# Vision tower: token tiles 2 and 3 in rounded terms, V weight differences in halves, V evicted ahead of an exponential, down sums inside the turn, last output tiles redistributed

### Which function is being tuned?

```python
h = einsum('bnf,of->bno', patches, W) + b + pos_emb                 # 1024 tokens x 256, 768 features
h = h + O(softmax(causal(QK / 8)) V) of layernorm(h)                # 16 heads of 64, 16 tokens per image
hq = float_quantize(relu(layernorm(h) @ w1.T + b1), 4, 3)           # 1024 hidden
h = h + float_quantize(hq @ float_quantize(w2, 4, 3).T + float_quantize(b2, 5, 10), 5, 10)
h = h + O(softmax(causal(QK / 8 + alibi)) V) of layernorm(h)
x = layernorm(h)                                                    # then the int8 product
q_lhs = clip(round(x / lhs_scale), -127, 127)                       # lhs_scale per token, absmax / 127
q_rhs = clip(round(rhs / rhs_scale), -127, 127)                     # rhs_scale per column
out = h + (q_lhs @ q_rhs) * lhs_scale * rhs_scale
```

### What was edited?

- Tokens: tiles 2 and 3 are computed like tiles 4 to 7. ScalarE rounds three more chunks of patches, VectorE takes three more differences, and TensorE does 36 products of rounded terms instead of 12 x 2 products in plain float32.
- V weights: of the two V pieces, VectorE first takes the differences of the columns for the first four V banks only (512 of 1024 columns); the other halves come after the statistics of the second half of the tokens, ahead of those of w1. The first V bank of the second column half waits for them.
- Pass 0: ScalarE evicts V bank 6 ahead of the exponential of unit 2 instead of behind it.
- Feed-forward: the turn's first three tiles, then the down sums of tiles 0 and 1, then the turn's fourth tile, then the down sums of tiles 2 and 3. The first down sum waits for the last hidden chunk only ahead of its eighth term.
- End: tile 5 (y index HT + 1) is scaled by ScalarE and finished by GpSimd; tiles 6 and 7 have a product bank each and are scaled and finished by VectorE; VectorE takes the last transposed columns ahead of the scales; the last four stores go in the order 4, 6, 7, 5.

```diff
@@ -358,6 +359,8 @@
...
+        sixth_bank = dslot[D_AT[PASSES - 1, "s", UNITS - 1] % D_RING][:, 1, :]
         block = ctx.enter_context(nc.Block())
...
@@ -375,11 +378,11 @@
...
                 sp.dma_start(out[:, i:i + 2, :], y[:, i:i + 2, :]).then_inc(y_out, 16)
-            for i in range(HT, TILES):
-                if i % 2 == 0:
-                    sp.wait_ge(y_ready, HT + (i - HT) // 2 + 1)
+            for i in (HT, HT + 2, HT + 3, HT + 1):
+                if i < HT + 2:
+                    sp.wait_ge(y_ready, i + 1)
                 else:
-                    sp.wait_ge(y_last, (i - HT) // 2 + 1)
+                    sp.wait_ge(y_last, i - HT - 1)
                 sp.dma_start(out[:, i, :], y[:, i, :]).then_inc(y_out, 16)
...
@@ -474,11 +477,13 @@
...
-            def finish_sixth():
-                pool.wait_ge(sixth_scaled, 1)
-                pool.wait_ge(h_kept, 3)
-                pool.tensor_tensor(y[:, HT + 2, :], y[:, HT + 2, :], h[:, HT + 2, :], ALU.add).then_inc(y_ready, 1)
+            def finish_fifth():
+                pool.wait_ge(fifth_scaled, 1)
+                pool.tensor_tensor(y[:, HT + 1, :], y[:, HT + 1, :], rsb[:, :], ALU.mult).then_inc(y_columns, 1)
+                pool.wait_ge(y_columns, HT + 2)
+                pool.wait_ge(h_kept, 2)
+                pool.tensor_tensor(y[:, HT + 1, :], y[:, HT + 1, :], h[:, HT + 1, :], ALU.add).then_inc(y_ready, 1)
...
@@ -542,7 +547,7 @@
...
             finish_fourth()
-            finish_sixth()
+            finish_fifth()
...
@@ -573,10 +578,17 @@
...
-            def turn(stage, normalised):
+            def turn(stage, normalised, tiles=range(HT)):
                 pe.wait_ge(xn_ready, normalised)
-                for i in range(HT):
+                for i in tiles:
                     transpose(("x", stage, i), i)
+            def turn_and_down(stage, normalised, half):
+                turn(stage, normalised, range(HT - 1))
+                down(half, 0)
+                turn(stage, normalised, (HT - 1,))
+                down(half, 1)
...
@@ -630,6 +642,8 @@
...
                         late, ready = 2, lambda: pe.wait_ge(lo_ready, 2)
+                elif p == 0 and n == HT:
+                    pe.wait_ge(v_rest, 2)
                 elif n == 0:
...
@@ -749,11 +763,13 @@
...
                     pe.wait_ge(w2_ready, 4)
-                    pe.wait_ge(act_emptied, A["f", half, KH - 1] + 1)
+                    pe.wait_ge(act_emptied, A["f", half, KH - 2] + 1)
                 slot, full = d_use(("down", half, s))
...
                     for f in range(KH):
+                        if s == 0 and e == 0 and f == KH - 1:
+                            pe.wait_ge(act_emptied, A["f", half, f] + 1)
                         mm = pe.matmul(slot[:, e, 0:D], hq[:, f, i * P:(i + 1) * P], w2q[:, f, :],
...
@@ -773,11 +789,7 @@
...
                 bank = a_use(("product", half, s))
-                if half == 1 and s == D_OUT - 1:
-                    pe.wait_ge(act_emptied, A["int8", 1, HT - 2] + 1)
-                    pe.wait_ge(last_columns, 1)
-                else:
-                    pe.wait_ge(act_emptied, A["int8", half, 2 * s + 1] + 1)
+                pe.wait_ge(act_emptied, A["int8", half, 2 * s + 1] + 1)
                 for e in range(2):
...
@@ -785,17 +797,28 @@
...
-            def embed_full(s):
-                slot, full = d_use(("embed", s))
+            def last_products():
+                banks_of = (sixth_bank, a_use(("product", 1, 1)))
+                for e in range(2):
+                    i = HT - 2 + e
+                    if e == 0:
+                        pe.wait_ge(act_emptied, A["int8", 1, i] + 1)
+                    else:
+                        pe.wait_ge(last_columns, 1)
+                    for k in range(KD):
+                        mm = pe.matmul(banks_of[e][:, 0:D], xqT[:, 1, k, i * P:(i + 1) * P], rq[:, k, :],
+                                       start=(k == 0), stop=(k == KD - 1))
+                    mm.then_inc(sixth_full if e == 0 else act_full, 1)
+            def embed_full():
+                slot, full = d_use(("embed", 0))
                 for k in range(KF):
-                    if s == 0:
-                        pe.wait_ge(loaded[f"first{k}"], 16)
-                    elif k % 2 == 0:
-                        pe.wait_ge(loaded[f"patches1_{k // 2}"], 16)
+                    pe.wait_ge(loaded[f"first{k}"], 16)
                     for i in range(2):
-                        x = first[:, k, D + i * P:D + (i + 1) * P] if s == 0 else patches[:, 0, k, i * P:(i + 1) * P]
-                        mm = pe.matmul(slot[:, i, 0:D], x, tok_w[:, k, :], start=(k == 0), stop=(k == KF - 1))
+                        mm = pe.matmul(slot[:, i, 0:D], first[:, k, D + i * P:D + (i + 1) * P], tok_w[:, k, :],
+                                       start=(k == 0), stop=(k == KF - 1))
                 mm.then_inc(full, 1)
...
@@ -808,9 +831,9 @@
...
                             pe.wait_ge(tok_lo_ready, g + 1)
-                            pe.wait_ge(patch_hi_ready, 3 * (s - 2) + g + 1)
+                            pe.wait_ge(patch_hi_ready, 3 * (s - 1) + g + 1)
                         else:
-                            pe.wait_ge(patch_lo_ready, 3 * (s - 2) + g + 1)
+                            pe.wait_ge(patch_lo_ready, 3 * (s - 1) + g + 1)
                         for e in range(2):
...
@@ -831,9 +854,8 @@
...
-                n = D_AT[PASSES - 1, "s", UNITS - 1]
                 for _ in range(WARM_END):
-                    pe.matmul(dslot[n % D_RING][:, 1, 0:P], ones[:, :], ones[:, :], start=True, stop=True)
+                    pe.matmul(sixth_bank[:, 0:P], ones[:, :], ones[:, :], start=True, stop=True)
...
@@ -923,9 +945,8 @@
...
             warm_up()
-            embed_full(0)
-            embed_full(1)
-            for s in range(2, HALVES * D_OUT):
+            embed_full()
+            for s in range(1, HALVES * D_OUT):
                 embed(s)
...
@@ -934,13 +955,9 @@
...
             up_some(0, 3, 4, 5, 6, 7)
-            turn("ffn", 4)
-            down(0, 0)
-            down(0, 1)
+            turn_and_down("ffn", 4, 0)
             up_some(1, *range(KH))
-            turn("layer 1", 5)
-            down(1, 0)
-            down(1, 1)
+            turn_and_down("layer 1", 5, 1)
             project_qk(2, 0)
...
@@ -954,7 +971,7 @@
...
                 int8_transpose(1, i)
-            int8_product(1, 1)
+            last_products()
             assert issued == [len(A), len(D_AT)]
...
@@ -1153,10 +1170,10 @@
...
                 empty_qk(p, 7)
+                if p < PASSES - 1:
+                    empty_v(p, 6)
                 if p == 0:
                     exp(p, 2)
-                if p < PASSES - 1:
-                    empty_v(p, 6)
                 empty_o(p, 1)
...
@@ -1214,7 +1231,9 @@
...
             def round_patches(s, g):
-                if g == 0:
+                if s == 1:
+                    act.wait_ge(loaded[f"patches1_{g}"], 16)
+                elif g == 0:
                     act.wait_ge(loaded[f"patches{s}"], 16)
...
@@ -1274,9 +1293,11 @@
...
             act.wait_ge(scales_ready, 1)
-            act.activation(y[:, HT, :], filled(("product", 1, 0))[:, 0:D], ACT.Identity,
-                           scale=tscale[:, HT:HT + 1]).then_inc(act_emptied, 1)
+            bank = filled(("product", 1, 0))
+            act.activation(y[:, HT, :], bank[:, 0:D], ACT.Identity, scale=tscale[:, HT:HT + 1]).then_inc(act_emptied, 1)
             empty_int8(1, 2, 3)
+            act.activation(y[:, HT + 1, :], bank[:, D:2 * D], ACT.Identity, scale=tscale[:, HT + 1:HT + 2])\
+                .then_inc(fifth_scaled, 1)
             assert emptied[0] == len(A) - 2
...
@@ -1393,13 +1414,12 @@
...
-            def scaled(s, e):
-                n = A["product", 1, s]
-                i = HT + 2 * s + e
-                return dve.scalar_tensor_tensor(out=y[:, i, :], in0=abank[n % A_RING][:, e * D:(e + 1) * D],
-                                                scalar=tscale[:, i:i + 1], in1=rsb[:, :], op0=ALU.mult, op1=ALU.mult)
+            def scaled(i, bank):
+                step(dve.scalar_tensor_tensor(out=y[:, i, :], in0=bank[:, 0:D], scalar=tscale[:, i:i + 1],
+                                              in1=rsb[:, :], op0=ALU.mult, op1=ALU.mult))
             def add_h(i):
+                dve.wait_ge(dve_step, done[0] - TILES + 1 + i)
                 dve.wait_ge(h_kept, i - HT + 1)
...
@@ -1422,6 +1442,14 @@
...
+            def split_v(c, piece):
+                at = piece * PIECE + c * (HDIM // 2)
+                cols = slice(at, at + HDIM // 2)
+                hi, lo = (wqkv[:, part, :, :].rearrange("p k n -> p (k n)")[:, cols] for part in (HI, LO))
+                dve.wait_ge(hi_ready, INIT_ORDER[0].index(piece) + 1)
+                return dve.tensor_tensor(lo, raw[0][:, cols], hi.bitcast(F32), ALU.subtract)
             def quantise_rhs():
...
@@ -1492,6 +1520,7 @@
...
```

(29 more changed lines are left out.)

### What did one profiled run look like?

How to read it: one execution, slowest core, us unless ns; L and a number is a source line. 1 busy time by engine, 2 the same in 40 slices (tenths; PEclk the granted TensorE clock), 3 DMA queues, 4 the chain that set the end, 5 groups by cost and what they waited for, 6 DMA issues and landing times.

```text
span 289.9 us, 7941 instructions
## 1 busy us (share of the span) xinstructions
PE 282.0 (97%) x3406; PEld 240.2 (83%) x3406; DVE 221.0 (76%) x439; ACT 170.0 (59%) x303; POOL 98.6 (34%) x112
## 2 busy tenths in 40 slices
PE   8999999999999999999999999999999999999982
PEld 7898787888798788898888888788898987888981
DVE  0479989999669887970478597999980797988775
ACT  2387775864653367737386734657737564766741
POOL 4010250307334103437132220408433310195862
PEclk9999999999999999999999999999999999999999
DMA  6999300000000000310480000000000000000112
GB/s 216 398 406 417 112 2 2 3 2 2 0 5 0 2 1 2 111 39 2 135 337 1 0 2 1 2 2 0 5 2 2 0 0 2 2 3 2 40 38 72
DMA packets 6771, 17.22 MB, mean 59 GB/s; under 512 B 1360, under 2 KB 3024, under 8 KB 6224
## 3 DMA queue, kind: packets, MB, share of 16 engines
q1 hardware_dynamic: 6736, 16.71, 15.6%
HBM read 15.66 MB, written 1.05 MB: 58 GB/s over the span
## 4 chain that ended last, share of the span: by engine, by line
PE 85%; DVE 10%; ACT 2%; issue 1%; POOL 1%; DVEq 0%; ACTq 0%; POOLq 0%
PE banks L603 47%; PE banks L674 5%; PE dslot L719 5%; PE dslot L720 5%; PE dslot L731 5%; PE dslot L652 4%; PE dslot L798 4%; DVE kept L1548 3%; PE dslot L757 2%; DVE pt L1584 2%; PE banks L573 2%; PE banks L830 1%; PE dslot L819 1%; PE dslot L820 1%; PE dslot L822 1%
## 5 line engine op out<-in xcount | busy, mean ns | idle before, releaser
L603 PE MATMUL banks<-xt,wqkv 128*128 128x512 f32 x384 | 91.4, 394 | 0.0
L603 PEld LDWEIGHTS banks<-xt,wqkv 128*128 128x128 f32 x384 | 71.7, 188 | 16.1
L603 PE MATMUL banks<-wqkv,xt 128*128 128x512 f32 x192 | 50.4, 402 | 0.0
L1584 DVE STREAM_TRANSPOSE pt<-work 32x512 f32<-32x512 f32 x64 | 45.0, 703 | 1.2
L603 PEld LDWEIGHTS banks<-wqkv,xt 128*128 128x128 f32 x192 | 34.9, 188 | 8.1
L492 POOL TENSOR_TENSOR ot_lo<-early,ot_hi 128x512 fp32r<-128x512 f32 x16 | 20.8, 1321 | 59.6 <-ACT ot_hi L1034 59.6
L492 POOL TENSOR_TENSOR ot_lo<-ot_full,ot_hi 128x512 fp32r<-128x512 f32 x14 | 18.0, 1306 | 41.9 <-ACT ot_hi L1034 41.9
L1552 DVE TENSOR_TENSOR work<-dslot,alibi 32x512 f32<-32x512 f32 x32 | 22.0, 687 | 11.4 <-PE dslot L652 10.5
L720 PE MATMUL dslot<-wo_lo,ot_hi 128*128 128x256 f32 x128 | 30.5, 278 | 0.0
L1548 DVE COPY_PREDICATED kept<-keep,dslot 32x512 f32<-32x512 uint32 x32 | 23.7, 740 | 6.9 <-PE dslot L652 6.1
L410 POOL TENSOR_TENSOR rstd<-veps,mhalf 128x4 f32<-128x4 f32 x7 | 10.1, 1440 | 49.6 <-DVE veps L1319 49.6
(11 more groups left out here) (176 smaller groups left out, 528.5 us busy)
## 6 DMA issues: line engine op xcount, KB each, us to landing
work<-wqkv_dram SPq DMA_DIRECT2D x6, 512.0 KB, 10.4
early<-wqkv_dram SPq DMA_DIRECT2D x6, 512.0 KB, 5.1
ot<-w_dram SPq DMA_DIRECT2D x2, 1024.0 KB, 16.2
early<-first_dram SPq DMA_DIRECT2D x6, 256.0 KB, 4.8
early<-patches_dram SPq DMA_DIRECT2D x2, 768.0 KB, 7.5
wo<-wo_dram SPq DMA_DIRECT2D x1, 1024.0 KB, 16.3
early<-wo_dram SPq DMA_DIRECT2D x1, 1024.0 KB, 9.5
early<-patches_dram SPq DMA_DIRECT2D x3, 256.0 KB, 6.2
```

The lines of the kernel that those rows point to most:

```text
L603: mm = pe.matmul(out, lhsT(a, k), rhs(b, k), start=((k, a, b) == terms[0]), stop=((k, a, b) == terms[-1]))
L1584: last = dve.transpose(pt[rows, q % 2, :, near], S[rows, q % 2, :, :])
```

### How long did it take before?

| | before |
|---|---|
| median of 3 runs | 291.49 us |
| the profiled execution | 291.72 us |
| its span | 289.9 us |
| TensorE (PE) busy | 282.0 us, 97% |
| VectorE (DVE) busy | 221.0 us, 76% |
| ScalarE (ACT) busy | 170.0 us, 59% |
| GpSimd (POOL) busy | 98.6 us, 34% |
| granted clock | 0.999 |
| three differences of 512 patch columns on VectorE (at 21.00) | 1.89 us |
| VectorE's split of w1 (at 34.61) | 2.29 us |

### What was predicted before the run?

TensorE was taken to bound the kernel nearly everywhere, with VectorE beside it only in pass 0. From 291.5 us, 0.9 (pass 0), 0.4 (feed-forward) and 0.3 (end) were subtracted, giving 289.9 us, range 289.1 to 290.9 us.

### Did it help?

The edit hardly moved the run time (-0.41%).

The changed kernel takes 290.42 us (median of 6 runs, 289.81 to 290.62), beside 291.41 us for the kernel before (6 runs, 291.11 to 292.07) on the same chip. The ratio is 0.9959, with a 95% interval of 0.9946 to 0.9971: faster by 0.41%, or 1.2 us of 291.4. The profiled execution took 290.59 us and has a span of 288.7 us, 1.2 us less than the 289.9 us before.

What follows compares the result with a forecast made beforehand.

Steps and rivals of the forecast that it cites:

- TensorE's lead at the first V product: Start of the kernel: with tiles 2 and 3 in rounded products, TensorE reaches the first V product about 1.6 us sooner.
- half of 11.74 us: Token products: plain float32 tiles 2 and 3 were taken to cost about 5.9 us, against 4.3 us for rounded products.
- Most of that is not kept: Pass 0: VectorE's nearly dense work from normalisation to first mask lets the masks start only perhaps 0.3 us sooner.
- The 0.9 us forecast for pass 0: Pass 0: masks perhaps 0.3 us sooner, plus 0.58 us from evicting V bank 6 early, were to give 0.9 us.
- V bank 6 ahead of the exponential: Pass 0, ScalarE: evicting V bank 6 first takes 0.58 us out of the run from the exponential to the turn.
- Down sums inside the turn: Feed-forward part: down sums ahead of the fourth tile remove a wait, 0.2 us in each half, 0.4 us together.
- The end: End of the kernel: VectorE's last scalings start sooner, but it then does two additions; a gain of 0.3 us.

### Why the prediction came near, and where its steps missed

The forecast was 289.9 us in a range of 289.1 to 290.9; measured were 290.42 us, 1.2 us below the kernel before by the ratio, where 1.6 us were forecast. The direction and the range held; the sum did not hold term by term.

The main cause of the gain is TensorE's own time in two places. Computing tiles 2 and 3 in rounded terms let the V products start 0.82 us sooner (24.32 and not 25.14); with those tiles alone back in plain float32 the kernel took 291.04 us (0.9986 of the kernel before, against 0.9959 with the whole change), by the ratios 0.8 us more. Putting the down sums inside the turn took TensorE's wait for the last hidden chunk away, 0.34 us in each half by the chain; with the turn alone in one piece the kernel took 290.81 us (0.9978), by the ratios 0.55 us more. The rest of the change moved the time by nothing that the timed runs tell apart from zero.

Step by step:

- **TensorE's lead at the first V product, forecast 1.6 us: too large by a factor of two.** The mis-sized term was half of 11.74 us for the plain products of tiles 2 and 3. The first half of those records is not as fast as the second, because TensorE's clock had not yet risen: in the changed kernel the first seven records start 0.43 us apart and the others 0.22 us apart, and the record of the granted clock begins, at full speed, where the spacing changes (6.66 us). The 24 of tiles 0 and 1 take 6.61 us there. What is left of the 11.74 is 5.1 us, all at the full clock, and three times 1.44 us is 4.3: 0.8 us.
- **"Most of that is not kept", masks 0.3 us sooner: wrong.** The masks came 0.81 us sooner. From the first V product to the masks it took 12.52 us before and 12.53 us after, and 12.53 us with tiles 2 and 3 back in plain float32: the masks followed TensorE. VectorE could follow because it had stood idle for 0.60 us ahead of them and because its normalisation began 0.49 us sooner (19.21, before 19.70). The forecast took the end of VectorE's work, which did come only 0.29 us sooner, as the start of the masks, though the trace before named the scores as the releaser. The 0.9 us forecast for pass 0 came out (0.82 and 0.08 us) by luck: a lead too large, a share kept too small and an eviction priced too high cancelled.
- **V bank 6 ahead of the exponential, forecast 0.58 us: wrong in size and in what it set off.** The turn could gain no more than its wait, 0.37 us. And GpSimd's differences of O now start at 63.54, just ahead of VectorE's multiplication at 63.70, which then takes 1.67 us and not 0.69. That delays the exponential of unit 3 and the O evictions, and the QK products of the next pass lose 0.3 us. With the exponential first again the multiplication took 0.69 us, the wait at the turn was back, and the kernel took 0.9958 of the kernel before, against 0.9959: nothing net.
- **Down sums inside the turn, forecast 0.2 us in each half: right in mechanism, too small.** It was 0.34 us. The wait can be read off the chain as the time between the end of the up products (147.52) and the start of the down sums (148.73), 1.21 us, less the 0.88 us of the eight dense transposes.
- **The end, forecast 0.3 us: missed.** VectorE's last addition did come 0.2 us nearer to the first statistics of the last tiles. But tile 5's store is now issued behind tile 7's, so that two issues follow the last addition: 0.83 us of issuing instead of 0.55. With the old end alone put back the ratio was 0.9957, the same; with only the order of the stores changed to 4, 6, 5, 7 the issues took 2.36 and not 2.63 us, and the ratio was 0.9951.

The whole in the two profiles: 0.82 us from the tiles, 0.08 from the swap, 0.69 from the turns, less 0.3 us in one block of score products late in the last pass (1.25 us where it takes 0.93) and 0.1 at the end, is the 1.2 us of the spans. Those 0.3 us showed in this profile and in that of the kernel with the exponential first, and in none of the other six, the kernel before among them; no row says what TensorE waited for, and the cause stays open. So does the worth of the V differences in halves: with them whole, in an execution in which the clock rose early, the scores came 0.3 us later behind the first V product, but the kernel took 0.9967 (0.9955 to 0.9979) of the kernel before, which is not told apart from 0.9959.

The multiplication's stretch is what the Trainium skill, page "SBUF — State Buffer", section "Who interferes with whom", leads one to expect: a VectorE instruction with two inputs in SBUF contends with a GpSimd instruction that reads SBUF, the ports that they share are an exclusive lock, and the order of issue decides which of the two is blocked. The traces here agree: 1.67 us when it came 0.16 us after GpSimd, 0.69 us when it came 0.33 us ahead of it (63.94 and 64.27).

### What carries over to other kernels?

Read a gain off the wait that it removes, not off the instruction that is moved: a 0.58 us eviction taken out of the way of a 0.37 us wait is worth 0.37 us at most, and what starts sooner must be followed until the engines meet again. Before pricing a part of a stretch by its share of the records, look whether they all run at one pace: at the start of this kernel a plain float32 record takes 0.43 us until the clock rises and 0.22 us from then on. Where a trace names the releaser of a wait, price a lead by that releaser and not by the end of the waiting engine's own work. At the end, order the stores by when their data are complete: with all three forms of the end that were profiled here the span ended 1.7 to 1.8 us behind the last issue.

### What did the runs show of the hardware?

- VectorE's 128x512 multiplication took 0.69 us when it started ahead of GpSimd's subtraction of the same size and 1.67 to 1.71 us when it started 0.16 us behind it, in all eight profiles (two of the first kind, six of the second): a shift of a few tenths on ScalarE decides between the two.
- TensorE works from 0.98 us on in all eight profiles, but the record of its granted clock begins, at full speed, anywhere between 3.95 and 7.15 us. Up to there a plain float32 record of 256 columns takes 0.43 us, behind it 0.22 us. Where it rose at 4.50 us the first 24 records took 5.58 us and the first V product came at 23.33; where it rose at 7.15 us they took 6.85 us, by the same code, and the first V product came at 24.40. So profiles of single executions are best compared by distances between two events behind it.
- In the first stage an earlier TensorE meets VectorE soon: in the run with only the order of the stores changed, the V products started at 23.64 and the masks at 36.24, 12.60 us later and directly behind the differences of w1, 1.40 us behind the first scores. In the other seven profiles (23.33 with the V differences whole, 23.88 or later with the halves) the masks came 1.32 to 1.33 us behind the first scores, so TensorE still set them.
